# Last frequency row of four inverse chunks at once, seven output transfers, and a reordered second sample

## The edit

The last row's copies lay out four chunks at partitions 0, 32, 64 and 96, and `last_back` runs for four chunks at a time, ahead of `rows_back`. The inverse row products use four PSUM banks in turn, not three, and the column products four, not five. The output goes out in seven transfers. The power for the second sample's second normalisation runs on GpSimd; that normalisation is split between VectorE and ScalarE. ScalarE makes the second sample's high kernel parts. The order of the work is changed on all engines, and the fillers with it (15 calls with 53 products before, 10 with 39 after, the early ones not counted).

```diff
--- before.py
+++ after.py
...
@@ -139,7 +140,7 @@
         n_room = norm[:].rearrange("p g m -> p (g m)")
         n_d = C * LP
         dsel = n_room[:, 0:n_d].rearrange("p (o l) -> p o l", o=C)
-        last = wx[0:LP + QB].rearrange("p v b k n -> p (v b k n)")[:, 0:n_d].rearrange("p (o l) -> p o l", o=C)
+        last = wx[0:3 * LP + QB].rearrange("p v b k n -> p (v b k n)")[:, 0:n_d].rearrange("p (o l) -> p o l", o=C)
 
         u_room = u[:].rearrange("p v i j q -> p (v i j q)")
         warm_room = t_hl[:, 0, 0:512]
@@ -175,8 +176,8 @@
             return u_banks[s][v][:, 0:2 * KJ * K1].rearrange("p (h j i) -> p i j h", h=2, j=KJ)
 
         last_ps = fw[1]
-        zr_ps = bank[5:8]
-        zc_ps = bank[0:5]
+        zr_ps = [*bank[5:8], bank[0]]
+        zc_ps = bank[1:5]
 
         def const(name, rows=P):
             a, b = F32_CONSTS[name]
...
@@ -256,11 +257,11 @@
         RN = ((0, 2 * CG), (2 * CG, G))
         NPOOL = 4
         XN = [[(xn_scalar, k // 2 + 1) for k in range(TCH)],
-              [(xn_vector, 1), (xn_vector, 2), (xn_scalar, 4), (xn_pool, 1), (xn_pool, 2), (xn_pool, 3)]]
+              [(xn_vector, 1), (xn_vector, 2), (xn_scalar, 4), (xn_vector, 3), (xn_scalar, 5), (xn_scalar, 6)]]
 
         LE = (0, 4, 8, 12, 15, K1)
         FINAL_POOL = tuple(S * k for k in range(3, ZCH - 2))
-        OUT = ((0, 2), (2, 4), (4, 5), (5, 6), (6, 7), (7, ZCH))
+        OUT = ((0, 2), *((k, k + 1) for k in range(2, ZCH)))
 
         def store_out(eng, a, b):
 
@@ -324,11 +325,12 @@
             load_corners(0, 6)
             load_corners(6, 18)
             store_x2(0)
+            store_x2(1)
             reload_x2(0)
-            store_x2(1)
             reload_x2(1)
             store_out(sp, 0, 2)
-            store_out(sp, 2, 4)
+            store_out(sp, 2, 3)
+            store_out(sp, 3, 4)
             store_out(sp, 4, 5)
             store_out(sp, 5, 6)
             store_out(sp, 6, 7)
@@ -366,20 +368,16 @@
                 dst = xin[:, S - 1, CG * k:CG * k + CG]
                 nc.gpsimd.tensor_tensor(dst, o32[:, k], dst, ALU.add).then_inc(x2_pool, 1)
 
-            def normalise2(*ks):
-                pool.wait_ge(nrm2_done, S)
-                pool.wait_ge(t_ps, TCH * (S - 1))
-                for k in ks:
-                    a, b = TG * k, TG * k + TG
-                    nc.gpsimd.tensor_scalar(norm[:, a:b].rearrange("p g m -> p (g m)"), xin[:, S - 1, a:b].rearrange("p g m -> p (g m)"),
-                                            nrm2[:, S - 1, 0:1], nrm2[:, S - 1, 1:2], ALU.mult, ALU.add).then_inc(xn_pool, 1)
-
             nc.gpsimd.memset(half[:], -0.5).then_inc(zeroed, 1)
             pool.wait_ge(zeroed, CLEARED)
 
             def root():
                 pool.wait_ge(root_in, 1)
                 nc.gpsimd.tensor_tensor(rtmp[:, 1:2], rtmp[:, 0:1], half[:], ALU.pow).then_inc(root_done, 1)
+
+            def root2():
+                pool.wait_ge(root2_in, 1)
+                nc.gpsimd.tensor_tensor(rtmp2[:, 1:2], rtmp2[:, 0:1], half[:], ALU.pow).then_inc(root2_done, 1)
 
             def clear_last():
                 pool.wait_ge(kern_done[0], S)
@@ -412,14 +410,12 @@
             o_low(2, 1)
             o_low(3, 1)
             o_low(4, 1)
-            clear_last()
             add_residual(0)
             add_residual(1)
             add_residual(2)
+            clear_last()
             add_residual(3)
-            normalise2(3)
-            normalise2(4)
-            normalise2(5)
+            root2()
             clear_d()
             final_add(0)
             final_add(1)
@@ -442,6 +438,11 @@
                 a, b = GN[s][n]
                 nc.scalar.activation(g_b[:, 0, a:b, 1:W + 1], xin[:, s, a:b], ACT.Identity, bias=nrm[:, s, 4:5], scale=nrm[:, s, 3:4]).then_inc(gh_done, 1)
 
+            def weights_high(v):
+                act.wait_ge((c1_ps, c2_ps)[v], NCH * (S - 1))
+                act.wait_ge(kern_done[v], S)
+                nc.scalar.mul(kern[v][:, 0].rearrange("p n d m -> p (n d m)"), kern_ps[v][:, 0:2 * DX * M], w_sc[:, v:v + 1]).then_inc((kw1_done, kw2_done)[v], 1)
+
             def gate_exps(s):
                 act.wait_ge(gate_max, s + 1)
                 nc.scalar.activation(ge[:], lg_ps[s], ACT.Exp, bias=nmx[:], scale=1.0, accum_out=gden[:, 0:1]).then_inc(gate_exp, 1)
@@ -529,9 +530,9 @@
                 act.wait_ge(zeroed, ALL_CLEARED)
                 for t in (0, 1):
                     n = len(range(t, K1, 4))
-                    ps = last_ps[C * t:C * t + QB, 0:C * n].rearrange("p (l o) -> p o l", l=n)
-                    nc.scalar.copy(last[0:QB, :, t:K1:4], ps)
-                    ins = nc.scalar.copy(last[LP:LP + QB, :, t:K1:4], ps)
+                    for m in range(4):
+                        ps = last_ps[C * t:C * t + QB, 0:C * n].rearrange("p (l h m o) -> p m h o l", l=n, h=2, m=4)
+                        ins = nc.scalar.copy(last[LP * m:LP * m + QB].rearrange("p (h m o) l -> p m h o l", h=2, m=4)[:, m, :, :, t:K1:4], ps[:, m])
                 ins.then_inc(last_scalar, 1)
 
             def d_start(a):
@@ -544,13 +545,13 @@
 
             def z_copy(k):
                 act.wait_ge(i1_ps, k + 1)
-                nc.scalar.copy(z[:, 2 * k:2 * k + 2], zr_ps[k % 3][:, 0:2 * S * W].rearrange("p (o n) -> p o n", o=2)).then_inc(z_done, 1)
+                nc.scalar.copy(z[:, 2 * k:2 * k + 2], zr_ps[k % 4][:, 0:2 * S * W].rearrange("p (o n) -> p o n", o=2)).then_inc(z_done, 1)
 
             def final_copy(k):
 
                 act.wait_ge(i2_ps, S * k + 1)
                 n = FINAL_POOL.index(S * k)
-                ps = zc_ps[S * k % 5][0:H, 0:4 * W]
+                ps = zc_ps[S * k % 4][0:H, 0:4 * W]
                 nc.scalar.copy(out_copies[:, n].rearrange("n (s o m) -> n s o m", s=S, o=2),
                                ps.rearrange("n (o s m) -> n s o m", o=2, s=S)).then_inc(out_copy, 1)
 
...
@@ -576,25 +577,27 @@
             gate_exps(1)
             relu(4, 0)
             g_high(1, 0)
-            normalise(1, 1)
+            weights_high(0)
             residual(1, 0)
             g_high(1, 1)
+            normalise(1, 1)
             residual(1, 1)
             relu(0, 1)
+            weights_high(1)
             relu(1, 1)
+            normalise2(0, (0, 8))
+            normalise2(0, (8, 16))
             relu(2, 1)
-            normalise2(0, (0, 8))
+            t_high(0, 0)
             relu(3, 1)
+            t_high(1, 0)
             relu(4, 1)
-            t_high(0, 0)
-            t_high(1, 0)
+            t_high(2, 0)
+            normalise2(0, (16, 24))
+            t_high(3, 0)
             conv_copy(0)
-            normalise2(0, (8, 16))
             conv_copy(1)
-            normalise2(0, (16, 24))
-            t_high(2, 0)
             conv_copy(2)
-            t_high(3, 0)
             t_high(4, 0)
             conv_copy(3)
             t_high(5, 0)
@@ -602,9 +605,11 @@
             y_high(1, 0)
             y_high(2, 0)
             normalise2(1, (8, 12))
+            normalise2(1, (16, 20))
             t_high(0, 1)
             t_high(1, 1)
             t_high(2, 1)
+            normalise2(1, (20, 24))
             t_high(3, 1)
             t_high(4, 1)
             t_high(5, 1)
@@ -617,9 +622,9 @@
             u_out(0, U_PARTS[2:4])
             u_out(1, U_PARTS[0:2])
             u_out(1, U_PARTS[2:4])
+            last_row()
             d_start(0)
             d_start(1)
-            last_row()
             d_start(2)
             d_start(3)
             d_start(4)
...
@@ -790,10 +795,19 @@
                 step(nc.vector.bn_aggr(stat2[:, 1:3], bst2[:].rearrange("p a b -> p (a b)")))
                 spread(slots2, stat2, st2_rhs)
 
+            def x2_variance():
+                dve.wait_ge(st2_sum, S)
+                step(nc.vector.bn_aggr(mv2[:], st2_ps[S - 1]))
+                nc.vector.tensor_scalar(rtmp2[:, 0:1], mv2[:, 1:2], EPS, None, ALU.add).then_inc(root2_in, 1)
+
             def x2_norm(s):
-                dve.wait_ge(st2_sum, s + 1)
-                step(nc.vector.bn_aggr(mv2[:], st2_ps[s]))
-                y, f = rsqrt(mv2[:, 1:2], EPS)
+                if s == 0:
+                    dve.wait_ge(st2_sum, s + 1)
+                    step(nc.vector.bn_aggr(mv2[:], st2_ps[s]))
+                    y, f = rsqrt(mv2[:, 1:2], EPS)
+                else:
+                    dve.wait_ge(root2_done, 1)
+                    y, f = rtmp2[:, 1:2], 1.0
                 nc.vector.tensor_scalar(nrm2[:, s, 0:1], y, f * GS, None, ALU.mult)
                 nc.vector.scalar_tensor_tensor(out=nrm2[:, s, 1:2], in0=mv2[:, 0:1], scalar=-f * GS, in1=y,
                                                op0=ALU.mult, op1=ALU.mult).then_inc(nrm2_done, 1)
...
@@ -884,13 +898,13 @@
             bias_scales()
             g_low(0, 0)
             copy_ga(0, 0)
-            weights_high(0, 0)
-            biases(0)
-            weights_low(0, 0)
             g_low(0, 1)
             copy_ga(0, 1)
```

(175 more changed lines are left out.)

## The program it belongs to

```python
# x: (16, 32, 96, 96)
x = x + _L0_conv_ref(_gn(x), ...)   # per-sample mixed 3x3 kernels
x = x + _L1_conv_ref(_gn(x), ...)   # Fourier layer

# _L0_conv_ref
gate = softmax(x.mean(axis=(-2, -1)) @ gate_w.T + gate_b)
kw1 = einsum('be,eoihw->boihw', gate, experts_w1) + conv1_w      # kw2, kb1, kb2 alike
out = x + conv(relu(conv(x, kw1) + kb1), kw2) + kb2

# _L1_conv_ref
X = einsum('bcnm,in,jm->bcij', x, Px_f, Pt_f)                    # 33 x 33 kept frequencies
out_kept = einsum('bcij,coij->boij', X, weights_real + 1j * weights_imag)
out = real(einsum('boij,in,jm->bonm', out_kept, Px_i, Pt_i))
```

## The kernel as it stood

| what | value |
|---|---|
| time, median of 3 runs | 125.81 us (125.16 to 125.86) |
| the profiled execution's own time | 126.04 us |
| its span on the slowest core | 124.1 us (cores 122.5 to 124.1) |
| TensorE products busy | 110.5 us, 89% of the span |
| VectorE busy | 87.7 us, 71% |
| ScalarE busy | 65.1 us, 52% |
| GpSimd busy | 31.8 us, 26% |
| DMA read, written | 15.76 MB, 4.72 MB |
| chain of work that ended last: TensorE, VectorE, DMA, ScalarE | 59%, 15%, 7%, 6% |

### One profiled run, no edit

How to read it: one execution, slowest core, us unless ns; L and a number is a source line. 1 busy time by engine, 2 the same in 40 slices (tenths; PEclk the granted TensorE clock), 3 DMA queues, 4 the chain that set the end, 5 groups by cost and what they waited for, 6 DMA issues and landing times.

```text
span 124.1 us, 3737 instructions; the slowest of 8 cores (122.5 to 124.1 us)
## 1 busy us (share of the span) xinstructions
PE 110.5 (89%) x1552; PEld 64.0 (52%) x1552; DVE 87.7 (71%) x218; ACT 65.1 (52%) x112; POOL 31.8 (26%) x45
## 2 busy tenths in 40 slices
PE   6998699699999999899999998999769979999920
PEld 2334454245535554455554557689649955463400
DVE  4375299998994999999795957997684973336160
ACT  4002894996678750691989521694691631334400
POOL 7001004454244070074376330710000000001700
PEclk9999999999999999999999999999999989999997
DMA  2999999999999960077000018991760000015496
GB/s 58 254 261 271 312 333 319 317 337 334 328 313 327 316 239 20 3 186 200 0 0 0 5 28 184 291 247 27 188 192 5 5 5 0 5 45 151 104 283 183
DMA packets 15200, 20.71 MB, mean 167 GB/s; under 512 B 7248, under 2 KB 11856, under 8 KB 15184
## 3 DMA queue, kind: packets, MB, share of 16 engines
q1 hardware_dynamic: 15184, 20.48, 56.0%
HBM read 15.76 MB, written 4.72 MB: 165 GB/s over the span
## 4 chain that ended last, share of the span: by engine, by line
PE 59%; DVE 15%; DMA 7%; ACT 6%; issue 5%; SPq 3%; POOL 1%; DVEq 1%; ACTq 0%
PE bank L1008 20%; PE bank L1168 8%; DMA wx<-in_weights 7%; PE bank L1146 7%; PE bank L992 6%; PE bank L1207 5%; PE bank L1080 3%; PE bank L1088 3%; ACT u L524 3%; DVE bst L786 2%; DVE xin L777 2%; PE bank L1064 2%; DVE g_room L707 2%; ACT t_hl L501 2%; PE bank L1009 1%
## 5 line engine op out<-in xcount | busy, mean ns | idle before, releaser
L1008 PE MATMUL bank<-g_room,kern 128*64 128x480 f16 x90 | 20.5, 369 | 1.6 <-DVE g_room L707 0.9
L1009 PE MATMUL bank<-g_room,kern 128*64 128x480 f16 (+1 forms) x90 | 19.9, 362 | 0.0
L1008 PE MATMUL bank<-o_room,kern 128*64 128x480 f16 (+1 forms) x90 | 19.3, 361 | 0.0
L1009 PE MATMUL bank<-o_room,kern 128*64 128x480 f16 (+1 forms) x90 | 19.3, 361 | 0.0
L358 POOL TENSOR_TENSOR o_room<-o_room 128x480 f16<-128x480 f32 (+3 forms) x16 | 12.8, 800 | 19.4 <-ACT o_room L477 18.8
L1008 PEld LDWEIGHTS bank<-g_room,kern 128*64 128x64 f16 x90 | 8.9, 109 | 9.8 <-issue 4.5
L992 PE MATMUL bank<-cst 128*128 128x512 f16 x53 | 13.8, 380 | 0.0
L865 DVE TENSOR_TENSOR o_room<-bank,o_room 96x384 f32<-96x384 f32 x13 | 6.6, 548 | 9.9 <-PE bank L1207 9.9
L1008 PEld LDWEIGHTS bank<-o_room,kern 128*64 128x64 f16 x90 | 9.1, 109 | 8.3 <-issue 2.2
L475 ACT ACTIVATE o_room<-bank,kb,wsc 128x480 f32<-128x480 f32 (+2 forms) x12 | 7.9, 676 | 7.7 <-PE bank L1009 7.5
L997 PE MATMUL bank<-t_hl 96*128 96x512 f16 x37 | 10.8, 459 | 1.2 <-DVE t_hl L868 1.2
(11 more groups left out here) (130 smaller groups left out, 206.9 us busy)
## 6 DMA issues: line engine op xcount, KB each, us to landing
corn<-in_corners SPq DMA_DIRECT2D x16, 544.0 KB, 17.5
xin<-in_x SPq DMA_DIRECT2D x6, 384.0 KB, 8.0
x_scratch<-xin SPq DMA_DIRECT2D x8, 288.0 KB, 5.2
o_room<-x_scratch SPq DMA_DIRECT2D x16, 144.0 KB, 3.2
out<-o_room SPq DMA_DIRECT2D x2, 576.0 KB, 4.3
out<-o_room SPq DMA_DIRECT2D x4, 288.0 KB, 3.6
wx<-in_weights SPq DMA_DIRECT2D x2, 288.0 KB, 8.7
corn<-in_corners SPq DMA_DIRECT2D x2, 272.0 KB, 18.2
```

Source lines behind the costliest of these rows:

```text
L1008: nc.tensor.matmul(ps[0:64, 0:ng[0] * W], left[:, wp, d, :], lo[:, gp, a:a + ng[0], d:d + W], **edge)
L1009: ins = nc.tensor.matmul(ps[64:128, 0:ng[1] * W], right[:, wp, d, :], hi[:, gp, a:a + ng[1], d:d + W], **edge)
```

## Expected

The prediction took TensorE to set the pace in most stages, running fillers while it waits. Gains of 1.5 + 0.5 + 0.3 = 2.3 us, cut to 1.6 us for new waits, gave 124.2 us, range 122.2 to 126.6.

## Measured

The edit saved 3.1% of the run time.

The new kernel takes 121.44 us, the kernel before 125.64 us beside it: ratio 0.9688, 95% interval 0.9649 to 0.9727, so 3.1% or 3.9 us faster (the two medians are 4.2 us apart). Two of the new kernel's four runs had one die at a lower clock and are left out; 121.44 is the median of the other two (121.35 and 121.53).

A forecast was written before the change was run, and what follows sets the result against it.

The forecast's parts named there:

- convolution stage: Between 22.9 and 70.8 us: about ten TensorE fillers instead of 22; half of the twelve removed count, 0.26 us each, 1.5 us.
- Second normalisation: Pieces go from GpSimd (0.82 us each) to VectorE and ScalarE, the power to GpSimd; 0.5 us saved.
- Last row: In the inverse, one of four 0.9 us last-row product sets lay in a wait; the later ones give about 1.6 us.
- Four side by side: In the inverse, last-row products of four chunks on otherwise idle array rows should take little longer than two.
- Copies and selection: Eight last-row copies of 0.3 us come ahead of the selections; VectorE's, which releases the back products, ends about 1.3 us later.
- Tail and discount: The output's tail after the last product stays as it is; the 2.3 us sum is cut to 1.6 us for new waits.

## Afterwards

### Why the prediction was wrong

The forecast was 124.2 us (1.3% faster, at least 122.2 us); the time is 121.44 us. The direction was right, the size was not.

**Main cause, and the term that was mis-sized.** The convolution stage was put at 1.5 us, as half of twelve removed fillers (products that TensorE runs while it waits) at 0.26 us. It gave 2.55 us on the median core, and by another mechanism. Removing all 22 fillers of the stage and nothing else made the kernel 0.6% slower. What shortened the stage was VectorE's chain up to the first sample's second statistics, which ended 3.1 us earlier. Of these, 2.6 us came from three things: a kernel copy of 0.61 us moved to ScalarE; 1.65 us in which a 64x2304 copy had been held by a GpSimd subtraction that ran beside it (2.43 against 0.78 us); and 0.56 us in a last small step, which had run beside GpSimd too (0.88 against 0.32 us). Only 0.5 us came from closing VectorE's wait of 1.74 us for TensorE. With the kernel copies put back on VectorE in the new kernel, the 64x2304 copy was held again (2.78 us) and the time rose by 2.7 us to 124.15 us. With the first sample's old order put back, the time was 123.0 us; the 1.74 us wait returned, but most of the loss was a new wait of 1.39 us for the kernel copy on ScalarE. The prediction named the move of the copies and gave it no term of its own. The step that failed was to let TensorE set the pace of this stage, and to size it by TensorE's fillers.

**Second normalisation, 0.5 us.** The stage from the second statistics to the first mixing product gave 0.45 us by the medians, close to the forecast, but partly by luck. Four of the six cores that kept the full clock there took 15.3 or 15.4 us, against 16.3 or 16.4 before, a gain of 1.0 us; halved clocks on the other two cores took some of it back. The stage has a new order and fewer fillers too, and no run took these apart.

**Last row, 1.6 us.** The stage behind the first row product gave 1.7 us, but not as forecast. "Four side by side", the last-row products of four chunks in one set, do not take "little longer than two": a set takes 1.21 us, not 0.81, so the products themselves gave 1.2 us. The other 0.5 us are left over; shorter waits for ScalarE fit them and were not tested.

**Copies and selection, 1.3 us lost.** Only 0.7 us were lost between the first mixing product and the first row product. The last row's copies, now eight of a quarter each, took 0.23 us each and not 0.3: 1.85 us on VectorE, against 1.65 us for the four before. The prediction missed two other costs there. The last row's products of the mixing now stand second and wait 1.14 us for VectorE's last part of their input `u`, and the first set of last-row products of the inverse, for four chunks, takes 0.4 us longer. With the last row's gain the forecast was 0.3 us net; measured were 1.0 us.

**Tail and discount.** The tail after the last product, forecast unchanged, gave 0.2 us. The sum of 2.3 us was then cut to 1.6 us for "new waits", with no row behind it; that moved the forecast further off. Even uncut, 2.3 us would have been 1.6 us short of the 3.9 us measured.

**What stays open.** The new order up to the end of the convolutions alone gained 1.0 us of time, all the rest of the change alone 0.9 us, 1.9 of 3.9 together. Over all runs counted the median core is 1.7 and 1.3 us shorter with these halves and 4.3 us with both. Part of the gap is the clock (last section): among cores with a mean clock of 0.985 or more the gains are 2.2, 1.7 and 4.6 us. The last 0.7 us are not explained; the new kernel has only nine such cores.

### What to carry to other kernels

Fillers make a waiting TensorE look full: take them out of the busy time in thought, and follow the engine that feeds the stage. Look for the longest instruction of a shape, not the mean. One VectorE copy was three times as long as its twin, beside a GpSimd instruction, and 0.6 us of work put ahead of such a copy cost 2 us more. A wait that is closed is not a wait that is won: of 1.74 us only 0.5 arrived. A step moved to another engine goes with the order of what produces its input: alone it cost 3.2 us here, and within the whole reorder, taking it back cost 2.7 us.

### What the runs showed of the hardware

The time is the slowest core's, so a lower clock on a few cores shows in it: without its 22 fillers the kernel before had the same median span (123.05 against 123.0 us) and was 0.6% slower. In the new kernel's profiled run four of the eight cores have a stretch at the lower level (granted clock 0.5, 1.2 GHz) of 3 to 4 us, between 73 and 94 us and at different places. The kernel before kept full clock on all cores up to 98 us, and four of them had a granted clock of 0.81 between 98 and 103 us. In both kernels the clock also falls in the last few us of most cores. Stretches of the new kernel's slowest core: time, length, busy us (and instructions) of PE, PEld, DVE, ACT and POOL, then granted clock, DMA share and GB/s.

```profile
75.00:80.00 5.00, 4.80 (x110) 4.07 (x108) 4.28 (x8) 3.66 (x8) 0.50 (x1) 1.00 0.87 171
80.00:85.00 5.00, 4.27 (x85) 3.51 (x82) 2.00 (x5) 1.98 (x5) 0.00 (x0) 0.73 0.97 262
85.00:90.00 5.00, 4.05 (x55) 2.65 (x53) 4.70 (x9) 4.59 (x8) 0.00 (x0) 0.92 0.48 131
```

That core had 4.80 of 5 us busy before the clock fell, and lost part of what it had won: from the second statistics to the first mixing product it needed 16.6 us; the six cores at full clock there needed 15.3 to 16.3 us, four of them 15.3 or 15.4. Which core is cut, and when, differs between runs of one kernel; why was not tried.
